# Turning a graph's adjacency by transposing transfers instead of TensorE, in a four-layer graph network

## The chip, the cores and the metric

The kernel runs on one core of one Trainium2 chip. The metric is the device time of one execution in microseconds (us). TensorE (PE) multiplies and transposes into PSUM banks, VectorE (DVE) and ScalarE (ACT) work on tiles, GpSimd (POOL) does small side work, and SyncE (SP) only issues transfers. Each engine runs its own list of instructions in order; semaphores tie them together.

## The reference

Input x holds 32 graphs of 512 nodes with 256 features, and adj 32 matrices of 512 x 512 int32, which here hold only 0 and 1. Four layers run one after the other on each graph, and no graph depends on another:

```python
# --- layer 0 (adj_preln) ---
h = jnp.maximum(_layernorm(x, axis=-1), 0.0)
x = x + _L0_gnn_ref(h, adj, L0_gnn_W, L0_gnn_a)        # graph attention, elu
# --- layer 1 (adj_preln) ---
h = jnp.maximum(_layernorm(x, axis=-1), 0.0)
x = x + _L1_gnn_ref(h, adj, ...)                       # 8-head masked attention
# --- layer 2 (adj_preln) ---
h = jnp.maximum(_layernorm(x, axis=-1), 0.0)
x = x + _L2_gnn_ref(h, adj, ...)                       # edge scores by edge type 1 to 4
# --- layer 3 (adj_preln) ---
h = jnp.maximum(_layernorm(x, axis=-1), 0.0)
x = x + _L3_gnn_ref(h, adj, ...)                       # graph attention
```

Layers 0 and 3 are `softmax(where(adj, leaky(f_i + f_j), -1e9)) @ Wh`; they need the adjacency with columns on the partitions, because the probabilities are made already transposed. Layer 1 and 2 need it row by row.

## The kernel before

A graph's 512 rows stand as four tiles of 128 partitions. Each engine has a hand-laid order (`PE_ORDER`, `DVE_ORDER`, `ACT_ORDER`, `POOL_ORDER`, `SP_ORDER`), a list of steps `(stage, name, args)`. In pass p an engine runs the steps in that order, each for graph p - stage; five passes lead in, 27 run as a loop, and some lead out. So attention of one graph (layer 1) runs beside layer 0 of the next graph and layer 3 of the one before. A stage number is an engine's own: the same work can have stage 1 on one engine and 3 on another.

The work of one graph on TensorE in a steady period: 32 `scores` and 32 `probs_turn` (attention's products and the transposes of its probabilities), 8 `mix`, two `spread`, `output`; `gather` of layer 0 and 3 (8 matmuls each, four each); `turn` (transposing h) of four layers; `project`, `qk`, `v`, `edge`, `edge_turn`, `edge_gather`, and the `census`, a transpose that tells whether any edge type above 1 occurs (if so, `edge_rest` does more work; with these inputs it is skipped). Eight PSUM banks go round in three rings; a step waits until its bank has been read.

The adjacency goes as follows. SP loads it (`load_adj`, L603). POOL's `convert` (L664) limits it to -1 to 5 and writes it as bf16 to `adjc[0]`. DVE's `copy_adjc` (L1005) copies that to `adjc[1]`, which layer 2 reads (`edge_mask`, `count_over_one` L780), and `masks` makes attention's mask from `adjc[0]`. TensorE's `adjacency` step (L1174) transposes `adjc[0]` with 16 matmuls in two steps, and ACT's `adjacency_copy` (L726) takes them out of PSUM to `adjT[0]`, which `adj_apply` of layer 0 (L908) reads. DVE's `copy_adjT` (L1009) copies it to `adjT[1]` for `adj_apply` of layer 3, one period later.

At the handover of layers, a chain runs: `output` (L1122) on TensorE, `output_add` (L998), `stats` (L868) and `moments` (L873 to 876) on DVE, `rstd` on POOL (L655), `relu` on ACT (L701), `turn` on TensorE (L1116), `turn_copy` on ACT (L712); for layer 2 then `edge_scale` (ACT, L688) and `edge`. Layer 0's end is `gather`, `elu_scale` (DVE), `elu_parts` (ACT, L750 and 751), `elu_merge`, `elu_add` (DVE), then stats, moments, rstd, `relu` and `turn` of layer 1. After turn 1 come `qk`, `hi` (ACT), `lo` (DVE), then SP's `part` and `stack` (L608, L618), which bring the heads through DRAM to `qs` and `ks`, and `scores`.

Of the kernel before, what the change touches and what calls it, by code (L numbers as in the profile page):

```python
# [15 lines left out]
P = 128  # L16
F32 = mybir.dt.float32
F16 = mybir.dt.float16
BF16 = mybir.dt.bfloat16
# [18 lines left out]
PE_ORDER = [  # L38
    (1, "scores", 0, 0, 1), (1, "probs_turn", 0, 3, 0), (0, "turn", 0, 0), (2, "project", 3, 2), (1, "scores", 0, 1, 1),
    (2, "project", 3, 3), (1, "scores", 0, 1, 2), (1, "probs_turn", 0, 0, 0), (1, "scores", 0, 3, 1),  # L40
    (2, "project", 3, 0), (1, "probs_turn", 0, 0, 1), (1, "scores", 0, 2, 1), (1, "probs_turn", 0, 2, 0),
    (2, "project", 3, 1), (0, "turn", 0, 1), (1, "probs_turn", 0, 1, 1), (1, "scores", 0, 2, 2), (1, "mix", 0, 0),
    (1, "scores", 0, 3, 2), (1, "scores", 0, 0, 2), (0, "project", 0, 2), (2, "target", 3), (2, "peak", 3),
    (1, "probs_turn", 0, 2, 1), (1, "probs_turn", 0, 1, 2), (1, "probs_turn", 0, 2, 2), (1, "scores", 0, 3, 3),
    (1, "probs_turn", 0, 3, 2), (1, "probs_turn", 0, 3, 1), (0, "project", 0, 3), (1, "scores", 0, 1, 3),
    (1, "scores", 1, 1, 0), (1, "mix", 0, 1), (1, "scores", 1, 0, 0), (1, "scores", 0, 2, 3), (1, "probs_turn", 0, 0, 2),
    (1, "probs_turn", 0, 3, 3), (1, "scores", 0, 0, 3), (0, "project", 0, 0), (1, "probs_turn", 0, 1, 3),
    (1, "scores", 1, 3, 0), (1, "probs_turn", 0, 2, 3), (0, "project", 0, 1), (1, "scores", 1, 1, 1),
    (1, "probs_turn", 0, 0, 3), (1, "scores", 1, 2, 0), (1, "mix", 0, 2), (1, "probs_turn", 1, 1, 0),
    (1, "scores", 1, 3, 1), (1, "probs_turn", 1, 0, 0), (1, "mix", 0, 3), (0, "target", 0), (0, "peak", 0),  # L50
    (1, "probs_turn", 1, 1, 1), (2, "gather", 3, 1), (1, "scores", 1, 0, 1), (1, "scores", 1, 2, 1),
    (1, "scores", 1, 3, 2), (2, "gather", 3, 0), (1, "spread", 0), (1, "probs_turn", 1, 3, 0), (1, "scores", 1, 1, 2),
# [69 lines left out]
]  # L122

POOL_ORDER = [
    (4, "rstd", 2), (3, "rstd", 1), (3, "add_bias"), (2, "rstd", 0), (2, "convert"), (4, "rstd", 3), (3, "edge_clear"),
]

SP_ORDER = [
# [29 lines left out]
class Done:  # L158
# [30 lines left out]
    def first(self, step):  # L189
        return self.nth[step] == 0  # L190
# [1097 lines left out]
```

## Time and profile before

| | |
|---|---|
| Median of three runs | 3180.77 us (3177.84 to 3182.71) |
| Profiled execution, its own time | 3186.38 us |
| Its span, first to last instruction | 3184.5 us |
| TensorE busy | 2932.5 us (92%) |
| DVE busy | 2417.0 us (76%) |
| ACT busy | 2360.5 us (74%) |
| POOL busy | 349.1 us (11%) |

The times in the rows below are microseconds from the span's start. A row of a timeline merges instructions of one kind that follow each other; the length of a row of matmuls holds the tail of the last one, so the distance from one row's start to the next row's is what a step takes of TensorE's time. What stands in brackets is the engine's idle time before the row and who ended it. The steady period shown is one in the middle of the run.

### The profile page before, as it was taken

The page shows a single profiled execution, that of the slowest core. Times are in us where ns is not written, and L with a number is a line of the kernel's source. Part 1 is how long each engine was busy: PE and PEld are TensorE (multiplying, and loading weights), DVE is VectorE, ACT ScalarE, POOL GpSimd, SP SyncE. Part 2 cuts the span into 40 slices and gives each one's busy share as a digit, 9 for nine tenths or more (in the row PEclk, how much of TensorE's full clock was granted, in tenths as well). Part 3 has the DMA queues.
Part 4 walks back from the last instruction along what each step waited for, and adds up shares of the span by engine and source line. Part 5 has one row for each costly group of instructions (what it writes and reads, how often), then busy time and mean ns, then how long its engine had stood idle before and what let it go on. Part 6 is the DMA issues. An engine that isn't in the chain of part 4 may idle for free. (4 is left out here: it accounts for less than half of the span.)

```text
span 3184.5 us, 66580 instructions
## 1 busy us (share of the span) xinstructions
PE 2932.5 (92%) x22132; PEld 2170.2 (68%) x22132; DVE 2417.0 (76%) x6298; ACT 2360.5 (74%) x5314; POOL 349.1 (11%) x364
## 2 busy tenths in 40 slices
PE   4899999999999999999999999999999999999995
PEld 3576666766766776766776667776677776677763
DVE  3687777787787787787787787787777787778763
ACT  2787768887777887777887777887777887777862
POOL 0011110011110011110011110011110011110000
PEclk8999999999999999999999999999999999999997
DMA  2111110111110111110111110111110111110010
GB/s 70 47 54 61 61 43 26 53 59 59 59 48 17 53 59 59 59 51 15 52 59 59 59 49 23 47 58 59 59 59 16 50 53 59 59 59 22 24 47 7
DMA packets 145092, 154.26 MB, mean 48 GB/s; under 512 B 11648, under 2 KB 128640, under 8 KB 145024
## 3 DMA queue, kind: packets, MB, share of 16 engines
q1 hardware_dynamic: 145024, 153.40, 15.5%
q8 instruction: 37, 0.61, 0.1%
q14 instruction: 31, 0.25, 0.0%
HBM read 103.03 MB, written 50.33 MB: 48 GB/s over the span
## 5 line engine op out<-in xcount | busy, mean ns | idle before, releaser
L965 DVE CUSTOM_DVE_ANT_0 row_scores<-bank,mask 128x512 f32<-128x512 f32 x1024 | 691.3, 689 | 270.5 <-issue 190.6
L762 ACT ACTIVATE row_scores<-row_scores,rowmin 128x512 f32<-128x512 f32 x1024 | 741.0, 729 | 3.3 <-DVE rowmin L965 3.1
L1116 PE MATMUL bank<-ident,row_scores 128*128 128x128 f32 x4096 | 596.6, 278 | 29.5 <-ACT attend_probs L771 11.9
L1116 PEld LDWEIGHTS bank<-ident,row_scores 128*128 128x128 f32 x4096 | 465.0, 141 | 153.6 <-issue 66.8
L771 ACT COPY attend_probs<-bank 128x512 f32<-128x512 f32 x768 | 440.6, 590 | 67.5 <-PE bank L1116 59.0
L655 POOL TENSOR_TENSOR rstd<-veps,minus_half 128x4 f32<-128x4 f32 x128 | 129.9, 1015 | 2716.9 <-DVE veps L876 2716.9
L1122 PE MATMUL bank<-ks,qs 96*128 96x512 f16 x1024 | 357.9, 384 | 28.6 <-DVE rowmin L965 14.0
L701 ACT ACTIVATE hs<-xs,norm_bias,rstd 128x256 f32<-128x256 f32 x384 | 198.7, 588 | 163.0 <-POOL norm_bias L658 162.8
L1218 PE MATMUL bank<-attend_probs,values 128*32 128x128 f32 x8192 | 278.3, 277 | 0.2 <-ACT attend_probs L771 0.2
L1122 PE MATMUL bank<-w_scored,hT 128*128 128x258 f32 x1024 | 271.1, 388 | 2.6 <-ACT hT L712 2.5
L1122 PE MATMUL bank<-wh,back_probs 128*128 128x257 f32 x1024 | 245.0, 382 | 9.7 <-DVE back_probs L908 9.7
L1218 PEld LDWEIGHTS bank<-attend_probs,values 128*32 128x32 f32 x8192 | 209.1, 110 | 58.2 <-issue 52.3
L1122 PE MATMUL bank<-hT,ha 128*128 128x512 f32 x512 | 231.0, 604 | 15.4 <-ACT ha L688 15.4
L1122 PE MATMUL bank<-wh,front_probs 128*128 128x257 f32 x1024 | 234.8, 383 | 6.5 <-DVE front_probs L908 6.5
L1122 PE MATMUL bank<-hs,back_probs 128*128 128x256 f32 x1024 | 228.3, 381 | 0.8 <-ACT back_probs L805 0.8
L1122 PEld LDWEIGHTS bank<-wh,back_probs 128*128 128x128 f32 x1024 | 193.4, 191 | 40.8 <-DVE back_probs L908 9.9
L1116 PE MATMUL bank<-ident,hs 128*128 128x128 f32 x1024 | 145.3, 281 | 76.7 <-ACT hs L701 74.8
L1122 PEld LDWEIGHTS bank<-wh,front_probs 128*128 128x128 f32 x1024 | 191.7, 191 | 35.2 <-DVE front_probs L908 6.8
L1122 PEld LDWEIGHTS bank<-hs,back_probs 128*128 128x128 f32 x1024 | 195.9, 191 | 28.2 <-issue 1.2
L1122 PEld LDWEIGHTS bank<-w_scored,hT 128*128 128x128 f32 x1024 | 187.5, 194 | 30.7 <-ACT hT L712 3.6
L762 ACT ACTIVATION_READ_ACCUMULATOR row_scores<-row_scores,rowmin 128x1 f32 x1024 | 206.6, 202 | 0.0
L750 ACT ACTIVATE elu_pos<-bank,rcp 128x256 f32<-128x256 f32 x128 | 60.0, 469 | 189.0 <-DVE rcp L914 189.0
(112 smaller groups left out, 4783.5 us busy)
## 6 DMA issues: line engine op xcount, KB each, us to landing
adj_in<-in_adj SPq DMA_DIRECT2D x32, 1024.0 KB, 7.6
qs<-head_parts SPq DMA_DIRECT2D x192, 128.0 KB, 2.4
ks<-head_parts SPq DMA_DIRECT2D x192, 128.0 KB, 2.7
x_new<-in_x SPq DMA_DIRECT2D x32, 512.0 KB, 3.8
head_parts<-hi SPq DMA_DIRECT2D x64, 256.0 KB, 2.1
head_parts<-lo SPq DMA_DIRECT2D x64, 256.0 KB, 2.4
out<-result SPq DMA_DIRECT2D x32, 512.0 KB, 8.3
result<-in_L_gnn_a SPq DMA_DIRECT2D x4, 128.0 KB, 4.3
```

The source lines that it names most:

```text
L655: nc.gpsimd.tensor_tensor(rstd[:, l], veps[:, l], minus_half[:, :], ALU.pow).then_inc(pool_chain, 1)
L701: last = nc.scalar.activation(hs[i][:, t], x[:, t], ACT.Relu, bias=norm_bias[:, l, t:t + 1], scale=rstd[:, l, t:t + 1])
L750: nc.scalar.activation(elu_pos[:, t], bank[:, 0:D], ACT.Relu, scale=rcp[:, 0, t:t + 1])
L762: nc.scalar.activation(row_scores[:, slot], row_scores[:, slot], ACT.Exp, scale=-1.0, bias=rowmin[:, gr, n:n + 1], accum_out=row_den[:, gr ...
L771: nc.scalar.copy(attend_probs[:, (gr * NT + t) % P_SLOTS, hh], banks[bank_of["probs_turn", gr, hh, t]][:, :]).then_inc(probs_copied[gr].se ...
L965: nc.vector.tensor_tensor_reduce(out=row_scores[:, slot_of(gr, hh, t)], in0=banks[bank_of["scores", gr, hh, t]][:, :], in1=mask[0][:, t], ...
L1116: last = nc.tensor.transpose(bank[:, t * P:(t + 1) * P], src(t), ident[:, :])
L1122: last = nc.tensor.matmul(bank[:, a * width:(a + 1) * width], lhsT, rhs, start=(n == 0), stop=(n == len(sums) - 1))
L1218: last = nc.tensor.matmul(bank[hh * HD:(hh + 1) * HD, t * P:(t + 1) * P], values[:, q, e:e + HD], attend_probs[:, (gr * NT + t) % P_SLOTS, ...
```

## The change

TensorE's `adjacency` steps, ACT's `adjacency_copy` and DVE's `copy_adjc` and `copy_adjT` go. In their place SP issues `turn_adj`, four transposing transfers (128 x 512 bf16 each, one for each row tile of `adjc[0]`), and two plain copies of 512 KB between SBUF tensors, `copy_adjc` and `copy_adjT`. `convert` now also waits for the transposes of the graph before, and its wait for `adjc_copied` is one for a transfer. The bf16 identity `identb` goes. DVE signals at the end of `edge_rest` that it has passed (`rest_passed`), which `copy_adjc` waits for.

```diff
 SP_ORDER = [
-    (1, "load_x"), (2, "part", 0), (2, "stack", 0), (0, "load_adj"), (4, "store"), (2, "part", 1), (2, "stack", 1),
+    (3, "copy_adjT"), (2, "turn_adj"), (1, "load_adj"), (4, "store"), (1, "load_x"), (2, "part", 0), (2, "stack", 0),
+    (2, "copy_adjc"), (2, "part", 1), (2, "stack", 1),
 ]
 POOL_ORDER = [
-    (4, "rstd", 2), (3, "rstd", 1), (3, "add_bias"), (2, "rstd", 0), (2, "convert"), (4, "rstd", 3), (3, "edge_clear"),
+    (2, "rstd", 0), (2, "convert"), (4, "rstd", 3), (3, "edge_clear"), (3, "add_bias"), (3, "rstd", 2), (2, "rstd", 1),
 ]
...
+                    if name == "turn_adj":
+                        ready = converted.count(sp, now.graph)
+                        applied, copied = adj_applied[0].count(sp, now.graph - 1), adjT_copied.count(sp, now.graph - 1)
+                        sp.wait_ge(consts_made, POOL_CONSTS)
+                        sp.wait_ge(converted.sem, ready)
+                        if not isinstance(now.graph, int) or now.graph > 0:
+                            sp.wait_ge(adj_applied[0].sem, applied)
+                            sp.wait_ge(adjT_copied.sem, copied)
+                        for t in range(NT):
+                            if t:
+                                sp.wait_ge(consts_made, POOL_CONSTS)
+                            sp.dma_start_transpose(adjT[0][:, :, t * P:(t + 1) * P], adjc[0][:, t]).then_inc(adjT_ready.sem, 16)
+                    if name == "copy_adjc":
+                        converted.wait(sp, now.graph)
+                        counted.wait(sp, now.graph - 1)
+                        edge_masked.wait(sp, now.graph - 1)
+                        rest_passed.wait(sp, now.graph - 1)
+                        sp.dma_start(adjc[1][:, :, :], adjc[0][:, :, :]).then_inc(adjc_copied.sem, 16)
+                    if name == "copy_adjT":
+                        adj_applied[3].wait(sp, now.graph - 1)
+                        adjT_ready.wait(sp, now.graph)
+                        sp.dma_start(adjT[1][:, :, :], adjT[0][:, :, :]).then_inc(adjT_copied.sem, 16)
...
                     if name == "convert":
                         masks_ready.wait(pool, graph - 1)
                         adjc_copied.wait(pool, graph - 1)
-                        adj_landed.wait_with(pool, graph, consts_chain, 2)
+                        adjT_ready.wait(pool, graph - 1)
+                        adj_landed.wait_with(pool, graph, consts_chain, 1)
```

All of TensorE's, DVE's and ACT's orders are laid out anew; only the adjacency steps leave them. The stretches that matter, of TensorE from the last mix of attention to the end of the list:

```diff
 PE_ORDER = [
...
-    (1, "mix", 1, 2), (1, "probs_turn", 1, 2, 3), (0, "adjacency", 0), (1, "spread", 1), (1, "mix", 1, 3), (1, "census"),
-    (0, "adjacency", 1), (1, "output", 0), (1, "output", 1), (0, "gather", 0, 2), (0, "gather", 0, 0),
-    (0, "gather", 0, 3), (1, "turn", 2, 1), (1, "turn", 2, 0), (0, "gather", 0, 1), (1, "edge", 2), (1, "edge", 3),
-    (1, "edge", 0), (1, "edge", 1), (0, "turn", 1, 0), (0, "turn", 1, 1), (0, "qk", 1), (0, "qk", 0), (0, "qk", 3),
-    (1, "edge_rest"), (1, "edge_turn", 2), (1, "edge_turn", 0), (1, "edge_turn", 3), (1, "edge_turn", 1), (0, "v", 0),
-    (1, "edge_gather", 1), (1, "edge_gather", 3), (1, "edge_gather", 0), (1, "edge_gather", 2), (0, "scores", 0, 1, 0),
-    (0, "qk", 2), (0, "scores", 0, 3, 0), (0, "v", 1), (0, "probs_turn", 0, 1, 0), (0, "scores", 0, 2, 0),
-    (0, "scores", 0, 0, 0), (1, "turn", 3, 1), (1, "turn", 3, 0),
+    (1, "probs_turn", 1, 1, 3), (1, "probs_turn", 1, 2, 3), (1, "mix", 1, 2), (1, "spread", 1), (1, "mix", 1, 3),
+    (1, "output", 1), (1, "output", 0), (0, "gather", 0, 0), (0, "gather", 0, 1), (0, "gather", 0, 3), (1, "census"),
+    (1, "turn", 2, 0), (1, "turn", 2, 1), (0, "gather", 0, 2), (1, "edge", 1), (1, "edge", 0), (1, "edge", 2),
+    (1, "edge", 3), (0, "turn", 1, 0), (0, "turn", 1, 1), (1, "edge_rest"), (0, "qk", 0), (0, "qk", 1), (0, "qk", 2),
+    (0, "v", 1), (0, "qk", 3), (1, "edge_turn", 2), (1, "edge_turn", 0), (1, "edge_turn", 1), (1, "edge_turn", 3),
+    (0, "v", 0), (1, "edge_gather", 0), (0, "scores", 0, 1, 0), (0, "scores", 0, 2, 0), (1, "edge_gather", 1),
+    (0, "scores", 0, 1, 1), (0, "scores", 0, 0, 1), (1, "edge_gather", 3), (0, "scores", 0, 3, 0), (1, "edge_gather", 2),
 ]
```

Of DVE, from layer 3's adj_apply to layer 0's and on to the stats of layer 2 (new order alone; the new order's layer 3 weigh begins at the end of the list):

```python
    (3, "adj_apply", 3, 1), (2, "rowmax", 0, 2, 3), (3, "adj_apply", 3, 2), (3, "weigh", 3, 3), (2, "rowmax", 1, 1, 0),
    (3, "weigh", 3, 0), (3, "adj_apply", 3, 3), (1, "score_max", 0), (3, "adj_apply", 3, 0), (1, "z", 0),
...
    (2, "rowmax", 1, 1, 3), (3, "result", 3), (1, "weigh", 0, 1), (2, "rowmax", 1, 3, 3), (2, "rowmax", 1, 2, 3),
    (1, "weigh", 0, 0), (2, "probs_move", 1, 3, 2), (2, "probs_move", 1, 3, 3), (2, "invert", 1), (3, "result", 2),
    (1, "weigh", 0, 2), (1, "adj_apply", 0, 1), (2, "divide", 1), (1, "adj_apply", 0, 0), (3, "result", 1),
    (1, "adj_apply", 0, 3), (1, "adj_apply", 0, 2), (2, "output_add", 1), (2, "stats", 2, 2), (2, "stats", 2, 3),
    (2, "output_add", 0), (2, "stats", 2, 0), (2, "stats", 2, 1), (2, "moments", 2), (1, "elu_scale", 0),
```

Of ACT, the end of the list (the count of `count_over_one` stood before at the list's begin, ahead of the first `row_exp`):

```diff
 ACT_ORDER = [
...
-    (0, "outer", 0, 2), (1, "spread_copy", 1), (0, "adjacency_copy", 0), (0, "adjacency_copy", 1), (0, "elu_parts", 2),
-    (0, "elu_parts", 0), (1, "relu", 2), (0, "elu_parts", 3), (1, "turn_copy", 2, 1), (1, "turn_copy", 2, 0),
-    (1, "edge_scale"), (0, "elu_parts", 1), (0, "relu", 1), (0, "turn_copy", 1, 0), (0, "turn_copy", 1, 1),
+    (3, "probs_copy", 1, 2, 3), (3, "spread_copy", 1), (3, "count_over_one"), (2, "elu_parts", 0), (3, "relu", 2),
+    (2, "elu_parts", 1), (3, "turn_copy", 2, 0), (3, "turn_copy", 2, 1), (2, "elu_parts", 3), (3, "edge_scale"),
+    (2, "elu_parts", 2), (2, "relu", 1), (3, "edge_rest"), (2, "turn_copy", 1, 0), (2, "turn_copy", 1, 1), (2, "hi", 0),
+    (2, "hi", 1), (3, "edge_exp", 2), (3, "edge_exp", 1), (3, "edge_exp", 3), (3, "edge_exp", 0), (2, "hi", 2),
+    (3, "edge_copy_odd", 1), (2, "hi", 3), (3, "edge_copy_odd", 3),
 ]
```

## Rows read from the trace of the kernel before

**Rows 1.** One period: us, busy of PE, PEld, DVE, ACT, POOL, then clock, DMA share, GB/s

```profile
1515.53:1610.68 95.15, 90.25 (x693) 67.09 (x692) 75.17 (x198) 73.61 (x167) 10.86 (x11) 1.00 0.16 50
```

**Rows 2.** TensorE in order of time: start, length, line, operation, tiles, count, idle before

```profile
1519.97 0.38 PE L1122 MATMUL bank<-ks,qs 96*128 96x512 f16 x1
...
1573.41 0.61 PE L1174 MATMUL bank<-identb,adjc 128*128 128x128 bf16 x8
1573.86 0.61 PE L1116 MATMUL bank<-ident,rden_wide 128*128 128x128 f32 x4
...
1575.40 0.32 PE L1166 MATMUL bank<-ident,over_one 128*128 128x128 f32 x1
...
1576.40 3.69 PE L1122 MATMUL bank<-woT,heads 128*128 128x256 f32 x16 [0.23 <-issue]
1579.93 5.37 PE L1122 MATMUL bank<-wh,front_probs 128*128 128x257 f32 x24
1586.74 1.09 PE L1116 MATMUL bank<-ident,hs 128*128 128x128 f32 x8 [1.45 <-ACT hs L701]
...
1590.01 7.13 PE L1122 MATMUL bank<-hT,ha 128*128 128x512 f32 x16 [0.43 <-ACT ha L688]
1597.18 1.09 PE L1116 MATMUL bank<-ident,hs 128*128 128x128 f32 x8
1599.00 1.98 PE L1122 MATMUL bank<-hT,wkT 128*128 128x512 f32 x4 [0.73 <-ACT hT L712]
1600.82 1.88 PE L1122 MATMUL bank<-hT,wqT 128*128 128x512 f32 x4
1602.53 1.88 PE L1122 MATMUL bank<-hT,wkT 128*128 128x512 f32 x4
1604.68 1.97 PE L1116 MATMUL bank<-ident,edge 128*128 128x128 f32 x16 [0.27 <-ACT edge L799]
1606.48 1.89 PE L1122 MATMUL bank<-wvT,hT 128*128 128x256 f32 x8
```

**Rows 3.** GpSimd's line that converts the adjacency: durations, first and last start

```profile
L664 POOL TENSOR_SCALAR adjc<-adj_in x32: 1894/1895/1895, 27.1 to 2942.9; 128x2048 bf16<-128x2048 int32 x32
```

**Rows 4.** SP's queue in order of time, one graph's stack 0

```profile
1606.82 0.37 SPq L608 DMA_DIRECT2D head_parts<-hi  x1
...
1611.00 1.38 SPq L618 DMA_DIRECT2D ks<-head_parts  x3
```

**Rows 5.** DMA issues of the whole run: transfer, count, KB each, median us to landing

```profile
adj_in<-in_adj SPq DMA_DIRECT2D x32, 1024.0 KB, 7.6
...
ks<-head_parts SPq DMA_DIRECT2D x192, 128.0 KB, 2.7
x_new<-in_x SPq DMA_DIRECT2D x32, 512.0 KB, 3.8
```

**Rows 6.** ACT in order of time, around attention's begin and the layer handover

```profile
1519.89 2.00 ACT L780 ACTIVATE over<-adjc,minus_one 128x2048 bf16<-128x2048 bf16 x1 [2.33 <-DVE adjc L1005]
...
1522.69 0.71 ACT L762 ACTIVATE row_scores<-row_scores,rowmin 128x512 f32<-128x512 f32 x1
...
1583.81 0.47 ACT L750 ACTIVATE elu_pos<-bank,rcp 128x256 f32<-128x256 f32 x1 [0.48 <-DVE rcp L914]
...
1584.62 2.07 ACT L701 ACTIVATE hs<-xs,norm_bias,rstd 128x256 f32<-128x256 f32 x4
...
1590.19 0.47 ACT L751 ACTIVATE elu_exp<-bank,rcp 128x256 f32<-128x256 f32 x1
```

**Rows 7.** DVE in order of time, adjacency, output and stats of layer 2

```profile
1553.18 0.69 DVE L908 SCALAR_TENSOR_TENSOR back_probs<-adjT,back_probs 128x512 f32<-128x512 bf16 x1
...
1577.26 2.50 DVE L908 SCALAR_TENSOR_TENSOR front_probs<-adjT,front_probs 128x512 f32<-128x512 bf16 x4 [0.29 <-ACT adjT L726]
1579.67 1.28 DVE L998 TENSOR_TENSOR xs<-xs,bank 128x512 f32<-128x512 f32 x2
1580.98 1.41 DVE L868 BATCH_NORM_STATS2 stats<-xs 128x6 f32<-128x256 f32 x4
```

## Prediction before the run

> **What bounds the kernel now.** I read the stretches first: a period of the steady loop is 95.15 us, TensorE is busy for 90.25 of it at full granted clock, DVE for 75.17 and ACT for 73.61 [rows 1]. So TensorE's order sets the pace, and what counts is the time from one of its steps to the next. Then TensorE in order of time [rows 2]. Call S the start of layer 1's turn (1597.18; one period earlier 1502.03), and cut the period at the first scores, at the end of the last mix, and at the output projection:
> - turn 1 to first scores: 1502.03 to 1519.97, 17.94 us;
> - attention, first scores to the end of the last mix, where the census starts: 1519.97 to 1575.40, 55.43 us;
> - last mix to output: 1575.40 to 1576.40, 1.00 us;
> - output to the next turn 1: 1576.40 to 1597.18, 20.78 us.
>
> The sum is 95.15. In the last part TensorE waits where the layers hand over: before turn 2 (1.45), before the edge products (0.43), before the key projection (0.73) [rows 2]. There the chain stats, rstd, relu, turn, copy is the path, not TensorE's own work. In attention the stalls are many and small.
>
> How often a saving counts: the 32 conversions of adjacency start between 27.1 and 2942.9 [rows 3]; with fill and drain left out I take 30 periods. In the fill each graph runs alone and the transfers have time; in the drain the last layers are one chain that the change hardly touches. The profiled execution took 3186.38 us, 1.9 more than its span and 5.6 (0.2%) more than the median 3180.77; I subtract savings from the median. About 0.2%, or 6 us, is what a measurement of this kernel can tell from no change.
>
> **The deleted TensorE work.** One adjacency step takes 0.45 us from start to start (1573.41 to 1573.86) [rows 2]; there are two per graph. The first stands in full work and is a gain of 0.45. The second stands with the census between the last mix and the output, which waits for `divide` of that mix: those 1.00 us are the time mix, DVE, output needs anyway. In the new order nothing stands there, so the 1.00 us stays and becomes a visible wait. Gain 0, unless the wait proves shorter than the cover was.
>
> **Turn 1 to first scores.** The new order puts all four qk, both v, the edge turns and one edge gather before the first scores; before it were three qk, one v and four gathers. Slots: turns with the wait for their copy 1.82 (1597.18 to 1599.00); qk 1.71 (1600.82 to 1602.53); edge turns 1.80 (1604.68 to 1606.48); v and a gather are 8 matmuls like half of the output step, 3.53 / 2 = 1.76 (1576.40 to 1579.93) [rows 2]. New: 1.82 + 4 x 1.71 + 2 x 1.76 + 1.80 + 1.76 = 15.74. The wait that could break this is the stack transfer. From the issue of its parts to the last ks in place takes 1606.82 to 1611.00 + 1.38 + 2.7 = 8.3 us [rows 4, 5]. `lo` 1 ends, by an estimate from these slots, at S + 6.9 (turn and copy 1.82, two qk 3.42, then hi and lo, about 0.7 each): the heads are there at S + 15.2, 0.5 before they are wanted. I count 15.74, and up to 1 us more as the bad end.
>
> **Attention.** It loses adjacency 0 (0.45), qk 2 (1.71) and a v (1.76) and gains three edge gathers (5.28): + 1.36. Against that, ACT starts earlier. Before, the 2 us count and its 2.33 us wait for DVE's copy of adjc stood ahead of the first exponential, which came at 1522.69, 2.72 after the first scores [rows 6]. The count now comes after the last spread copy, where ACT gets idle; the first exponential needs only relu 0 and its rowmax, about 1.7 after the first scores. ACT is close to full in attention, so this 1.0 us lead ought to reach TensorE; as DVE's rowmax is also among its releasers I count half, 0.5. New: 55.43 + 1.36 - 0.5 = 56.29. The stalls of the new order can't be read from this trace. Bounds: if all of TensorE's idle 4.90 us of the period went, the saving would be 4.90 + 0.90 = 5.80; above, 1.5 us more stalls than now, about what the handover before turn 2 costs.
>
> **Output to turn 1.** Count from O, the start of output. Before, DVE ended its four adj_apply at 1577.26 + 2.50, O + 3.4, and only then added the outputs; the four stats ended at 1580.98 + 1.41, O + 6.0 [rows 7]. Now three of the adj_apply and one result (about 0.6) stand after `divide` and end at O + 2.4, the first output and its two stats are done under the second output, and the rest is short: second output at O + 3.5, output_add 0.64 (1.28 / 2), two stats 0.7, so O + 4.9 to 5.0 [rows 2, 7]. With one elu_scale moved behind the moments (0.1) the relu comes 1.1 earlier, and turn 2 at 10.34 (1576.40 to 1586.74) - 1.1 = 9.24. TensorE has two outputs, three gathers and the census for 8.9 of that. But then ACT's order loses some: between the turn copies and edge_scale now stands elu_parts 3, 0.81 us (1583.81 to 1584.62 [rows 6]), so the edge products start 3.27 (1586.74 to 1590.01) + 0.81 = 4.08 after turn 2. The next turn waits for relu 1, whose chain begins with the last elu_parts, which stands behind edge_scale: it ends 4.08 + 0.8 after turn 2, and from its end to turn 1 it was 1590.19 + 0.47 to 1597.18, 6.5 [rows 2, 6]: 11.4, where it was 10.44. New: 9.24 + 11.4 = 20.64, a gain of 0.14 in all.
>
> **The transfers.** A copy of 512 KB is not in the trace between SBUF tensors; the nearest row is the load of x, 512 KB, 3.8 us, and its bounds are 2.7 (128 KB) and 7.6 (the 1 MB load) [rows 5]; I take 3.8 + 0.4 to issue. The four transposes have no row at all. If each is like a 128 KB part, four issues of 0.4 and 2.7 to land make 4.3 us; if each takes the 7.6 us of the adjacency load, one after the other, 30 us. I take 8, nearer to the rows of their size. What hides them: SP issues copy_adjT after the last adj_apply of layer 3, and the transposes once that copy has landed; the reader is the first adj_apply of layer 0, which waits for all four. That was 1553.18 + 0.69 to 1577.26, 23.4 us [rows 7], and the new DVE order has four rowmax more in it and one result, one divide and the copy fewer, so it is no shorter. Less 4.2 for the copy, 19.2 us remain: covered. If the cover is gone, DVE stands in `adj_apply`, and behind it `divide` 1, so the output and the whole path.
> Other waits: SP in copy_adjT or turn_adj holds load_adj, the store, load_x, the parts; the first of these that is urgent is load_x, some 25 us later. copy_adjc stands behind stack 0 and holds part 1, whose heads are wanted only in the second half of attention. GpSimd's convert now waits for that copy, with rstd 3 behind it: about S + 13 + 4.2 + 1.9 = S + 19, and moments 3 come after the fourth edge gather, later than S + 21. Nothing. ACT's two adjT copies, DVE's two copies and identb's set-up go at no gain of their own, as both engines have over 19 us of idle in the period.
> By the Trainium skill, Advanced Engine Details and Errata, X-Bar Transpose, transposing transfers on trn2 are as fast as ordinary ones, at 350 to 400 GB/s; by an estimate from that, 0.4 us of moving for each 128 KB, and the sum stays as it is. No row here shows one.
>
> **Sum.** 15.74 + 56.29 + 1.00 + 20.64 = 93.67, so 1.48 less per period; x 30 = 44 us. 3180.8 - 44 = 3137.
>
> **The rivals.**
> 1. *Only the deleted step counts.* The new order stalls as often as the old, and 0.45 x 30 = 14 us remain: 3167; with 1 us of late heads, 0.55 lost per period, 3197. For it: the path is handovers between engines, and DVE and ACT have idle time already. Against: the count in front of ACT's first exponential is a visible delay. 22%.
> 2. *The transposes are late* (slower). Place: first adj_apply of layer 0; it decides from 19.2 / 4 = 4.8 us for each transfer, and the gain is gone at (19.2 + 1.5) / 4 = 5.2. At 7.6 each: (30.4 - 19.2 - 1.5) x 30 = 291 us more, 3472. For it: the transpose sends each row's 2-byte elements to different partitions, which no transfer of this trace does. Against: the DMA engines' share is 0.16 [rows 1], and no other transfer is issued in that stretch. 17%.
> The Trainium skill, DMA: Bandwidth & Descriptors, in the part on the newer chip's fast path, gives 262,144 sequencer cycles for 8,192 tiles of an SBUF to SBUF transpose in earlier generations, 32 each. If a tile were 256 B (the same page, SDMA does more than copy), a 128 KB transfer would be 512 tiles, by an estimate 14 us at the 1.2 GHz that Trainium Kernel Development and Optimization, NeuronCore Architecture, gives SyncEngine: four would take 55, and the kernel about 4,200. No row here shows it.
> 3. *The new order closes the small stalls too*: 3.7 us or more per period, under 3070. 6%.
>
> **How the numbers follow.** Forecast 3137, its own range 3070 to 3165: 55%. Of rival 1, half is still faster by over 0.2%, 7 points are within, 4 slower. Faster 0.55 + 0.06 + 0.11 = 0.72, same 0.07, slower 0.04 + 0.17 = 0.21. The range 3070 to 3195 leaves out rival 3 and nearly all of rival 2.
>
> **What would show it.** Right: a period near 93.7; the first exponential under 2 us after the first scores; no wait of DVE's first layer-0 adj_apply for a DMA; a visible wait of about 0.9 before the output; the edge products 4 us after turn 2; first scores 15.7 after turn 1. Wrong: transposes that land over 19 us after the copy of adjT; scores waiting for ks; or attention longer than 57 us.

## The result, and the profile after

The changed kernel takes 3150.21 us (median; 3148.49 to 3150.55), the one before 3181.74 us beside it on the same chip: ratio 0.9901, 95% interval [0.9884, 0.9918], so 1.0% or 31.5 us less. The profiled execution took 3150.24 us with a span of 3148.4; its span is 36.1 shorter than that of before. The forecast was 44 us less. The profiled execution of before, 3186.38 us, was 4.6 above the 3181.74; those 4.6 are in the 36.1 and not in the 31.5.

Busy time, share of the span and instructions, from the page of after:

```profile
PE 2902.6 (92%) x21620; PEld 2139.3 (68%) x21620; DVE 2375.6 (75%) x6234; ACT 2304.5 (73%) x5250; POOL 348.3 (11%) x362
```

TensorE lost 30 us of its 2932.5, DVE 41, ACT 56. By the row of a period TensorE is busy for 89.61 us instead of 90.25 and idle for 4.71 instead of 4.90. The period of the loop after, with busy PE, PEld, DVE, ACT, POOL, then clock, DMA share and GB/s (answers to [rows 1]):

```profile
1593.36:1687.68 94.32, 89.61 (x677) 66.27 (x676) 73.98 (x194) 71.84 (x164) 10.83 (x12) 1.00 0.21 67
```

TensorE after, in order of time (answers to [rows 2]):

```profile
1579.24 1.09 PE L1132 MATMUL bank<-ident,hs 128*128 128x128 f32 x8
...
1594.96 0.60 PE L1138 MATMUL bank<-ks,qs 96*128 96x512 f16 x2
...
1623.77 1.14 PE L1138 MATMUL bank<-w_scored,hT 128*128 128x258 f32 x4 [0.75 <-ACT wh L751]
...
1651.00 1.08 PE L1225 MATMUL bank<-attend_probs,values 128*32 128x128 f32 x32
1653.01 3.69 PE L1138 MATMUL bank<-woT,heads 128*128 128x256 f32 x16 [0.93 <-issue]
...
1662.58 1.09 PE L1132 MATMUL bank<-ident,hs 128*128 128x128 f32 x8 [0.56 <-ACT hs L734]
...
1666.36 7.13 PE L1138 MATMUL bank<-hT,ha 128*128 128x512 f32 x16 [0.95 <-ACT ha L721]
1673.56 1.09 PE L1132 MATMUL bank<-ident,hs 128*128 128x128 f32 x8
1675.38 1.98 PE L1138 MATMUL bank<-hT,wqT 128*128 128x512 f32 x4 [0.73 <-ACT hT L745]
```

Cut as in the prediction (a mix takes 1.01 from its start to the next step, 1574.39 to 1575.40 before, so the last mix of after ends at 1652.01):

| Stretch of the period, us | before | forecast | after |
|---|---|---|---|
| turn 1 to first scores (1579.24 to 1594.96) | 17.94 | 15.74 | 15.72 |
| attention (1594.96 to 1652.01) | 55.43 | 56.29 | 57.05 |
| last mix to output (1652.01 to 1653.01) | 1.00 | 1.00 | 1.00 |
| output to next turn 1 (1653.01 to 1673.56) | 20.78 | 20.64 | 20.55 |
| sum | 95.15 | 93.67 | 94.32 |

Three of four stretches came within 0.1 us. Attention came 0.76 longer than the sum said, so a period gained 0.83 instead of 1.48. An attention "longer than 57 us" was one of the prediction's own signs of being wrong; at 57.05 it is met, narrowly. ACT and DVE in order of time, around attention's begin and at its end (answers to [rows 6, 7]):

```profile
1596.66 0.71 ACT L786 ACTIVATE row_scores<-row_scores,rowmin 128x512 f32<-128x512 f32 x1
...
1598.59 0.72 ACT L786 ACTIVATE row_scores<-row_scores,rowmin 128x512 f32<-128x512 f32 x1 [0.42 <-DVE rowmin L989]
...
1651.64 2.00 ACT L804 ACTIVATE over<-adjc,minus_one 128x2048 bf16<-128x2048 bf16 x1
```

```profile
1650.49 0.68 DVE L932 SCALAR_TENSOR_TENSOR front_probs<-adjT,front_probs 128x512 f32<-128x512 bf16 x1
1652.22 0.69 DVE L1014 TENSOR_TENSOR heads<-bank,rden 128x512 f32<-128x512 f32 x1 [1.04 <-PE bank L1225]
```

The first exponential (`row_exp`) comes 1.70 us after the first scores, where it was 2.72; the count (`count_over_one`) stands behind attention; the first row product of layer 0 (`adj_apply`, the line at 1650.49) waits for no transfer. Behind it VectorE waits 1.04 us for attention's last mix, which the division (`divide`, the line at 1652.22) reads. The transfers: SP's queue in order of time, then issues with count, KB and median us to landing, then GpSimd's wait (us in all, times, longest) (answers to [rows 4, 5]):

```profile
1626.45 0.47 SPq L637 DMA_DIRECT2D adjT<-adjT  x1
1629.39 5.13 SPq L627 DMA_TRANSPOSE adjT<-adjc  x4
1634.73 0.42 SPq L615 DMA_DIRECT2D adj_in<-in_adj  x1
```

```profile
adjc<-adjc SPq DMA_DIRECT2D x32, 512.0 KB, 3.3
adjT<-adjT SPq DMA_DIRECT2D x32, 512.0 KB, 2.9
...
adjT<-adjc SPq DMA_TRANSPOSE x128, 2.4
```

```profile
POOL adjc L697 <- DMA adjc<-adjc: 30.3, 31, 2.7
```

Four transposes are issued in 5.13 us, and the reader comes at 1650.49, 21.1 us after the first issue. GpSimd's wait for the copy, about 1 us per graph, shows in no stretch: the one behind it is as long as the sum said.

The rest of the gain lies outside the steady loop. From output to output, the third interval, in which VectorE's list enters the loop, went from 99.65 to 96.22 us, the last one from 97.06 to 93.91; the first output came 2.1 us earlier (143.59 to 141.51), and from the last one to the end it took 80.9 instead of 83.6. That is 2.6 and 2.3 beyond a period's own 0.83, and 2.1 and 2.7: nearly 10 us of the 36.1; by the medians, 31.5 less 31 x 0.83, about 6 remain. In the third interval half of the 2.6 is in one wait of TensorE's for VectorE, 2.49 us at 402.31 before, 1.24 at 398.66 after; VectorE stands idle just there, ahead of the first step of its list, for 2.98 us before (to 401.47) and 2.08 after (to 395.33).

### The profile page after: what moved, and what is told of

Same layout as the page of the kernel before. It is cut to its first block, busy times and chain, and to the rows that moved or that the text cites. A ratio compares the mean times of both kernels' runs of the same rounds, so it can differ in the third digit from the quotient of the medians.

```text
span 3148.4 us, 65755 instructions
## 1 busy us (share of the span) xinstructions
PE 2902.6 (92%) x21620; PEld 2139.3 (68%) x21620; DVE 2375.6 (75%) x6234; ACT 2304.5 (73%) x5250; POOL 348.3 (11%) x362
## 4 chain that ended last, share of the span: by engine, by line
PE 65%; ACT 18%; DVE 6%; issue 5%; POOL 3%; ACTq 1%; DVEq 0%; POOLq 0%
PE bank L1138 41%; PE bank L1132 17%; PE bank L1225 6%; ACT attend_probs L795 4%; ACT hs L734 3%; ACT hT L745 3%; POOL rstd L687 2%; ACT back_probs L768 2%; ACT row_scores L786 2%; DVE stats L892 2%; ACT ha L721 1%; DVE attend_probs L999 1%; DVE mv L897 1%; ACT elu_pos L774 1%; ACT elu_exp L775 1%
## 5 line engine op out<-in xcount | busy, mean ns | idle before, releaser
L989 DVE CUSTOM_DVE_ANT_0 row_scores<-bank,mask 128x512 f32<-128x512 f32 x1024 | 682.7, 688 | 265.0 <-issue 180.5
L1132 PE MATMUL bank<-ident,row_scores 128*128 128x128 f32 x4096 | 556.3, 276 | 13.6 <-ACT row_scores L786 2.3
L795 ACT COPY attend_probs<-bank 128x512 f32<-128x512 f32 x768 | 428.1, 589 | 82.5 <-PE bank L1132 63.2
L734 ACT ACTIVATE hs<-xs,norm_bias,rstd 128x256 f32<-128x256 f32 x384 | 200.2, 602 | 174.9 <-POOL norm_bias L690 174.9
L1138 PE MATMUL bank<-hs,back_probs 128*128 128x256 f32 x1024 | 241.5, 379 | 0.8 <-ACT back_probs L829 0.8
L999 DVE COPY attend_probs<-bank 128x512 f32<-128x512 f32 x256 | 173.4, 688 | 37.6 <-PE bank L1132 37.6
L786 ACT ACTIVATION_READ_ACCUMULATOR row_scores<-row_scores,rowmin 128x1 f32 x1024 | 199.3, 195 | 0.0
L1138 PEld LDWEIGHTS bank<-hT,ha 128*128 128x128 f32 x512 | 95.3, 191 | 152.8 <-issue 108.1
```

Of the source, the lines that this page charges most:

```text
L734: last = nc.scalar.activation(hs[i][:, t], x[:, t], ACT.Relu, bias=norm_bias[:, l, t:t + 1], scale=rstd[:, l, t:t + 1])
L786: nc.scalar.activation(row_scores[:, slot], row_scores[:, slot], ACT.Exp, scale=-1.0, bias=rowmin[:, gr, n:n + 1], accum_out=row_den[:, gr ...
L795: nc.scalar.copy(attend_probs[:, (gr * NT + t) % P_SLOTS, hh], banks[bank_of["probs_turn", gr, hh, t]][:, :]).then_inc(probs_copied[gr].se ...
L989: nc.vector.tensor_tensor_reduce(out=row_scores[:, slot_of(gr, hh, t)], in0=banks[bank_of["scores", gr, hh, t]][:, :], in1=mask[0][:, t], ...
L999: nc.vector.tensor_copy(attend_probs[:, (gr * NT + t) % P_SLOTS, hh], banks[bank_of["probs_turn", gr, hh, t]][:, :]).then_inc(probs_moved[ ...
L1132: last = nc.tensor.transpose(bank[:, t * P:(t + 1) * P], src(t), ident[:, :])
```

## The experiments

All kernels here do the whole computation; the one with the turn and both copies in the old order leaves out `copy_adjc`'s wait for `rest_passed`, which no graph needs here, as `edge_rest` is skipped. In the lines of the orders below, what stands as -step- is taken out and +step+ is put in. "Period" is from output to output in the middle of the run; the ratios are to the kernel before (the changed kernel: 0.9901, period 94.32).

| Run | median us | ratio, 95% interval | period |
|---|---|---|---|
| old order, turn by transfers | 3210.88 | 1.0090 [1.0076, 1.0104] | 96.10 |
| the same, banks kept | 3174.01 | 0.9975 [0.9966, 0.9985] | 94.97 |
| old order, turn and copies by transfers | 3218.51 | 1.0108 [1.0093, 1.0124] | 95.7 to 96.6 |
| new order, TensorE turns | 3215.31 | 1.0107 [1.0090, 1.0124] | 96.36 |
| count ahead of the exponentials | 3160.57 | 0.9929 [0.9915, 0.9942] | 94.50 |
| copies on VectorE | 3157.22 | 0.9916 [0.9902, 0.9930] | 94.44 |
| transposes twice | 3153.33 | 0.9912 [0.9897, 0.9927] | 94.32 |
| transposes four times | 3305.78 | 1.0387 [1.0371, 1.0403] | 98.9 |
| gather in the wait | 3169.50 | 0.9963 [0.9949, 0.9976] | 94.85 |
| that, an outer product late | 3170.81 | 0.9965 [0.9951, 0.9978] | 94.86 |
| edge scale first | 3156.95 | 0.9921 [0.9908, 0.9935] | 94.45 |
| features' copy early | 3149.64 | 0.9900 [0.9884, 0.9915] | 94.17 |

**The transfers without the new order.** First the turn alone, in the orders of before:

```diff
 PE_ORDER:   (1, "probs_turn", 1, 2, 3), -(0, "adjacency", 0),- (1, "spread", 1), (1, "mix", 1, 3), (1, "census"),
             -(0, "adjacency", 1),- (1, "output", 0), (1, "output", 1), ...
 ACT_ORDER:  -(0, "adjacency_copy", 0), (0, "adjacency_copy", 1)-
 DVE_ORDER:  (3, "adj_apply", 3, 1), +(2, "copy_adjT"),+ (1, "z", 0), ..., (2, "invert", 1), -(2, "copy_adjT"),- ...
 SP_ORDER:   ..., (2, "part", 1), (2, "stack", 1), +(1, "turn_adj")+
```

> The kernel before with its own orders, and only the turn of the adjacency made by transfers: TensorE's two adjacency steps and ScalarE's two copies of them are out, both copies for the later layers stay on VectorE. Theory A, that the deleted steps count by themselves where they stood in full work: one of two, 0.45 us per period, 30 periods, so 14 us less than before, about 3167. Theory B, that the whole gain of the change comes from its new order: within 3 us of before. Theory C, that the fill, the loop's entry and the drain gain too (in the changed kernel they gave about 10 us of its 36): if that lies in the transfers, 24 us less, about 3157.

It came out 0.9% slower than before, which no theory had: the period is 0.95 longer though 0.9 us of TensorE's work are gone. TensorE's timeline, waits of attention that before did not have (its other five are there in both kernels, to 0.01 us):

```profile
1539.58 0.39 PE L1124 MATMUL bank<-ks,qs 96*128 96x512 f16 x1 [0.63 <-DVE rowmin L967]
...
1569.33 0.82 PE L1124 MATMUL bank<-ks,qs 96*128 96x512 f16 x3 [0.36 <-DVE z_hi L894]
...
1587.60 1.08 PE L1211 MATMUL bank<-attend_probs,values 128*32 128x128 f32 x32 [0.24 <-ACT attend_probs L773]
```

The first is a wait for a bank, which VectorE's row maximum empties. The steps of a ring take its banks in turn, and with two steps gone from the ring of three, every step behind them has another bank, which another step held. To test that, the same kernel with the banks numbered as before, and VectorE's copy in a gap of its own:

```diff
                 ring = RING_OF(name, args)
+                if (name, *args) in (("spread", 1), ("gather", 0, 2)):
+                    in_ring[ring] += 1
...
 DVE_ORDER:  -(2, "copy_adjT"),- (1, "z", 0), ..., (2, "rowmax", 1, 3, 2), +(2, "copy_adjT"),+ (2, "rowmax", 1, 1, 2), ...
```

> The former kernel's orders with only the turn as transfers, as in the run that came out 28 us slower than before, but the result banks of TensorE's steps are numbered as if the two deleted steps still took theirs, and VectorE's copy of the turned adjacency stands in a gap of VectorE 3 us later. Theory A, that the slower time came from the banks (with two steps less the ring of three banks turns differently, and a score step waited 0.63 us for a row maximum that the old numbering had spared it) and from the copy's place (0.36): both waits are gone, and the deleted step counts 0.45 per period: 14 us less than before, about 3168. Theory B, that the transfers themselves cost the time: 20 us or more slower than before again.

Both the 0.63 and the 0.36 are gone, and the kernel is 0.25% faster than before: banks and the copy's place together had cost 1.15% (1.0090 to 0.9975), some 37 us, and not the transfers. No run parts the two; by the trace 0.63 per period was the bank's and 0.36 that of the copy, which stood ahead of `z`. But the deleted step does not bring its 0.45: a period gains 0.18, attention 0.14 of it (55.43 to 55.29). The third wait stays:

```profile
1663.49 1.08 PE L1213 MATMUL bank<-attend_probs,values 128*32 128x128 f32 x32 [0.24 <-ACT attend_probs L775]
```

So about half of the slot had covered ACT's last copy of probabilities. With both copies as transfers too, in the order of the first of these runs:

```diff
 DVE_ORDER:  -(0, "copy_adjc"),-  -(2, "copy_adjT"),-
 SP_ORDER:   (2, "stack", 0), +(1, "copy_adjc"),+ (0, "load_adj"), ..., (2, "stack", 1), +(2, "copy_adjT"),+ (1, "turn_adj")
```

> The former kernel's orders with the turn and both copies as transfers. Against the run that has only the turn as transfers: VectorE loses 2 us or so of copies per period, but the copy of the census mask lands about 1 us after the point where VectorE ended its copy, and ScalarE's count and first exponential of attention wait behind it. Theory A, that ScalarE's begin of attention sets TensorE's end of it: 1 us per period, 30 us slower than the run with the turn alone. Theory B, that ScalarE's begin is made up inside attention: within 5 us of that run.

ACT's count now waits for the transfer, and its first exponential comes 3.84 us after the first scores (1536.64 to 1540.48) instead of 2.72. The whole run is 7.6 us slower (3210.88 to 3218.51), a quarter of what theory A wanted. That is not the price of the 1.1 us alone: VectorE's copies are gone, and with them the waits of 0.63 and 0.36, while TensorE now waits 0.73 in every period for ACT's late `relu`, and up to 0.5 just ahead of it.

```profile
1537.91 2.00 ACT L807 ACTIVATE over<-adjc,minus_one 128x2048 bf16<-128x2048 bf16 x1 [3.69 <-DMA adjc<-adjc]
...
1540.48 0.71 ACT L789 ACTIVATE row_scores<-row_scores,rowmin 128x512 f32<-128x512 f32 x1
```

```profile
1543.30 1.09 PE L1135 MATMUL bank<-ident,hs 128*128 128x128 f32 x8 [0.73 <-ACT hs L737]
```

**The new order without the transposes.** TensorE and ACT have their adjacency steps back, and the bank numbers of all other steps stay, as one number of the ring of three is left out beside the two steps.

```diff
 PE_ORDER:   (1, "probs_turn", 1, 2, 3), +(0, "adjacency", 0),+ (1, "mix", 1, 2), +(0, "adjacency", 1),+ (1, "spread", 1),
 ACT_ORDER:  (3, "spread_copy", 1), +(2, "adjacency_copy", 0), (2, "adjacency_copy", 1),+ (3, "count_over_one"),
 DVE_ORDER:  (1, "weigh", 0, 2), -(1, "adj_apply", 0, 1),- (2, "divide", 1), -(1, "adj_apply", 0, 0),-
             (3, "result", 1), +(1, "adj_apply", 0, 1), (1, "adj_apply", 0, 0),+ (1, "adj_apply", 0, 3), ...
 SP_ORDER:   (3, "copy_adjT"), -(2, "turn_adj"),- ...
```

> The changed kernel's order, but TensorE turns the adjacency again in two steps of 0.45 us near the end of attention, ScalarE copies them behind its last spread copy, and VectorE's first row product of layer 0 stands behind its division and not ahead of it; the copies for the later layers stay transfers. With the run that had the transfers in the old order it parts the change into its order and its transfers. Theory A, that TensorE's slots add up: 0.9 us more per period, and up to 0.6 for ScalarE's copies ahead of the row products: 27 to 45 us slower than the changed kernel, 3177 to 3195. Theory B, that attention's end takes up what one engine does more, as it gave nothing back for what one did less: 0.3 us per period or less, so within 10 us of the changed kernel's 3150, and the order alone has the gain.

Theory A, and more, 65 us and not 27 to 45: a period is 2.04 longer than in the changed kernel. Attention grew by 1.40 (57.05 to 58.45): two slots of 0.45, the wait of 0.38 below, and 0.12. From output to turn 2 it takes 10.22 instead of 9.57; all four row products now stand behind the division and ACT's copies:

```profile
1680.93 0.61 PE L1195 MATMUL bank<-identb,adjc 128*128 128x128 bf16 x8 [0.38 <-ACT attend_probs L800]
...
1685.48 3.69 PE L1143 MATMUL bank<-woT,heads 128*128 128x256 f32 x16 [0.93 <-issue]
...
1695.70 1.09 PE L1137 MATMUL bank<-ident,hs 128*128 128x128 f32 x8 [1.21 <-ACT hs L730]
```

So here the order is a gain with the transfers only. With them the first row product stands in VectorE's wait ahead of the division (1.04 us are left of it, above); without them that wait is 3.05 us. In one placement of each, the turn by transfers alone brings 8 us, the order without it (the copies still transfers) costs 34, both together bring 31.5. Whether TensorE's steps could stand at a cheaper place in the new order was not tried.

**What sets the length of attention.** The runs do not end in one answer: where a wait was taken away, another stood close behind. Five runs on the changed kernel. ACT's count back to attention's begin:

```diff
 ACT_ORDER:  (2, "relu", 0), +(3, "count_over_one"),+ (3, "row_exp", 0, 1, 0), ..., (3, "spread_copy", 1), -(3, "count_over_one"),-
```

> The changed kernel with one step moved back: ScalarE's 2 us count stands ahead of its first exponential of attention again, as before the change. Theory A, the one of the prediction's sum, that half of ScalarE's lead of 1.0 us reaches TensorE: taking away 2.1 us of begin costs 1 us per period, 30 us, about 3180. Theory B, that the lead is lost again inside attention, where ScalarE waits for VectorE's row maxima: within 6 us of the changed kernel, and an attention of 57 us as there.

ACT in order of time; the first scores are at 1600.75:

```profile
1602.45 1.99 ACT L804 ACTIVATE over<-adjc,minus_one 128x2048 bf16<-128x2048 bf16 x1
...
1604.43 0.71 ACT L786 ACTIVATE row_scores<-row_scores,rowmin 128x512 f32<-128x512 f32 x1
```

The first exponential is 2.0 us later (3.68 after the scores instead of 1.70), and attention takes 57.23 instead of 57.05. Of ACT's lead 0.18 / 2.0, a tenth, reaches TensorE; the forecast had half of 1.0. The whole run lost about 9 us (0.9929 against 0.9901), 0.18 per period and the rest outside the loop.

A gather moved out of attention into the wait ahead of the output:

```diff
 PE_ORDER:   (1, "probs_turn", 1, 0, 2), -(2, "gather", 3, 1),- (1, "probs_turn", 1, 3, 2), ..., (1, "mix", 1, 3),
             +(2, "gather", 3, 1),+ (1, "output", 1), ...
 DVE_ORDER:  (1, "adj_apply", 0, 0), -(3, "result", 1),- (1, "adj_apply", 0, 3), (1, "adj_apply", 0, 2), +(3, "result", 1),+
```

> The changed kernel with one gather of layer 3 (1.7 us of TensorE) moved from attention's last third into the visible wait of 0.93 us between the last mix and the output, and its result on VectorE moved behind the row products. Theory A, that this wait is the time that mix, VectorE and output need anyway and that work put in it is free: 0.9 us per period gained, 28 us, about 3122. Theory B, that taking the gather out of attention leaves a stall there of the same size, as ScalarE and VectorE set the pace at its end: within 6 us of the changed kernel, with the stall shown in attention.

Attention lost 1.7 us of TensorE's work and is 0.23 shorter. The wait has moved to where the gather stood:

```profile
1654.16 3.57 PE L1132 MATMUL bank<-ident,row_scores 128*128 128x128 f32 x24 [0.82 <-ACT row_scores L786]
...
1660.27 2.00 PE L1138 MATMUL bank<-wh,back_probs 128*128 128x257 f32 x8
1662.11 2.10 PE L1138 MATMUL bank<-woT,heads 128*128 128x256 f32 x9
```

and the gather fills the old wait and 0.84 more (mix to output 1.84), so it is 0.6% slower than the changed kernel. If ACT's stream sets attention's end, less work on ACT ahead of those exponentials should shorten the 0.82:

```diff
 ACT_ORDER:  (3, "row_exp", 1, 3, 1), -(2, "outer", 0, 0),- (2, "outer", 0, 1), ..., (3, "probs_copy", 1, 2, 3), +(2, "outer", 0, 0),+
 DVE_ORDER:  -(1, "weigh", 0, 0),- ..., (1, "adj_apply", 0, 1), +(1, "weigh", 0, 0),+ (2, "divide", 1),
```

> The run with a gather moved into the wait ahead of the output, which waited 0.82 us in attention's last third for ScalarE's exponentials instead, and now one of ScalarE's outer products (0.71 us) stands behind its last exponentials of attention and not ahead of them; VectorE weighs it behind its first row product of layer 0. Theory A, that ScalarE's stream sets the end of attention: the wait falls from 0.82 to about 0.1, 0.7 us per period less than that run, 21 us, about 3149. Theory B, that another engine paces attention's end: within 6 us of that run's 3170.

It did not: 0.82 again, and the same period. Theory A falls. ACT does the outer product less there and waits for TensorE instead, at the copy of attention's first `spread`:

```profile
1645.51 0.59 ACT L801 COPY rden<-bank 128x512 f32<-128x512 f32 x1 [0.44 <-PE bank L1132]
```

Last the longest wait of attention itself, 0.75 at 1623.77:

```diff
 ACT_ORDER:  +(2, "copy_features", 0, 2),+ (3, "row_exp", 0, 1, 3), -(2, "copy_features", 0, 2),- (3, "row_exp", 0, 2, 3),
```

> The changed kernel with ScalarE's copy of one projected feature tile moved ahead of one exponential. In the changed kernel this copy starts 2 us after its projection, and TensorE's next projection, which needs its bank, waits 0.75 us for it: the longest wait of attention, and one that the old order did not have. Theory A, that this wait is the 0.76 us by which attention came out longer than the sum of the prediction: 0.75 us less per period, 30 periods, 22 us, about 3128. Theory B, that ScalarE's stream paces attention (it runs without a gap to attention's end, and the same exponentials end 52.6 us after the first scores also where TensorE had a gather less to do): TensorE reaches the end earlier and waits there, 0.2 us per period or less, within 6 us of the changed kernel.

That wait is gone, another of 0.28 stands a little earlier, and attention is 0.15 shorter (56.90):

```profile
1622.92 0.65 PE L1132 MATMUL bank<-ident,row_scores 128*128 128x128 f32 x4 [0.28 <-ACT wh L751]
```

The period is 0.15 shorter too (94.17), and the time is that of the changed kernel within the measurement: theory B. No kernel here beats the changed one beyond it.

The copies back on VectorE:

```diff
 DVE_ORDER:  (3, "adj_apply", 3, 0), +(2, "copy_adjT"),+ (1, "z", 0), ..., (1, "lo", 3), +(1, "copy_adjc"),+ (2, "edge_add", 0),
 SP_ORDER:   -(3, "copy_adjT"),- (2, "turn_adj"), ..., -(2, "copy_adjc"),- (2, "part", 1), ...
```

> The changed kernel with both copies of the adjacency back on VectorE, the one of the turned adjacency behind the last row of layer 3, the other behind the last low part; the turn stays a transfer. Theory A, the prediction's, that moving the copies has no price and no gain of its own as VectorE has over 19 us of idle time in a period: within 6 us of the changed kernel. Theory B, that VectorE's row maxima at attention's begin are late because VectorE is the short engine there: 1 us of copy ahead of them costs 1 us per period, 30 us more than the changed kernel.

It costs 0.12 us per period, all of it in attention (57.18), and 5 us in the run: the copies' move is worth next to nothing, as forecast.

**The handover.** In the changed kernel ACT's `relu` of layer 1 (L734) runs from 1671.43 to 1673.51, and TensorE goes from the edge products to turn 1 at 1673.56 without a wait, so the two end together there. The next run takes them apart; a preparation is one `elu_parts`.

```diff
 ACT_ORDER:  (3, "turn_copy", 2, 1), -(2, "elu_parts", 3),- (3, "edge_scale"), +(2, "elu_parts", 3),+ (2, "elu_parts", 2),
```

> The changed kernel with ScalarE's scale of the edges moved ahead of one of its preparations of the next features, which the change had put in front of it (0.8 us). Theory A, the prediction's chain, that the next turn waits for the chain of the last preparation and its normalization, which stands behind both: the edge products come 0.8 earlier, the next turn does not, and the time is within 6 us of the changed kernel. Theory B, that the edge products set the next turn: 0.8 us per period, 24 us faster, about 3126.

```profile
1667.23 7.13 PE L1138 MATMUL bank<-hT,ha 128*128 128x512 f32 x16 [0.36 <-ACT ha L721]
1675.16 1.09 PE L1132 MATMUL bank<-ident,hs 128*128 128x128 f32 x8 [0.79 <-ACT hs L734]
```

The edge products come 0.59 earlier (3.19 after turn 2 instead of 3.78), and the next turn then waits 0.79 that it did not before. Theory A: the chain of the last preparation sets it. The turn itself comes 0.13 later (20.68 after the output instead of 20.55), as that chain now starts later, and so the period is 0.13 longer (94.45).

**When transposes are late.** Sets of four, each after the former has landed:

```diff
+                        for k in range(2):          # 4 in the second run
                             for t in range(NT):
+                                if k and not t:
+                                    sp.wait_ge(adjT_ready.sem, landed)
                                 sp.dma_start_transpose(...)
```

> The changed kernel with the four transposing transfers made twice, the second set after the first has landed. In the changed kernel one set takes 7.5 us from first issue to the last landing and the reader, the first row product of layer 0, comes 13.6 us after that. Theory A, that the transposes are covered by that slack: 15.1 us for two sets, which end 6 us ahead of the reader, so within 6 us of the changed kernel. Theory B, that the transfers disturb others on their way (they double the transposes' share of the transfer engines): 20 us or more slower.

> The changed kernel with the four transposing transfers made four times, each set after the one before has landed. Four sets take 4 x 7.5 = 30 us, the slack of three further sets is 13.6, so the reader waits about 9 us, and about 1 of it VectorE had spare there. Theory A, the prediction's rival of late transposes with its place, the first row product of layer 0: 8 us per period, 30 periods, 240 us slower than the changed kernel, with a wait for the transfer at that step. Theory B, that the wait is hidden by the other work of attention's end: under 60 us slower.

Twice: the period is 94.32, to the hundredth that of the changed kernel, so theory A. Four times, SP and then VectorE:

```profile
1613.50 23.98 SPq L633 DMA_TRANSPOSE adjT<-adjc  x16
```

```profile
1638.61 0.69 DVE L938 SCALAR_TENSOR_TENSOR front_probs<-adjT,front_probs 128x512 f32<-128x512 bf16 x1 [3.91 <-DMA adjT<-adjc]
```

The wait is at the step that the rival named. From first issue to last landing the four sets took 25.1 us (1613.50 to 1638.61), 6.3 for one set and not the 7.5 of my expectation, and the reader was ready 21.2 after the first issue. The 3.91 of wait cost 4.56 per period (98.88): 2.87 ahead of the output, 1.69 between output and turn 2. That it is 155 us more than in the changed kernel and not 240 comes from the shorter set: the wait is 3.91 and not 9.

## Why the prediction was right, and where not

- **First stretch, turn 1 to scores:** 15.74 by slots, 15.72 measured. The heads came in time.
- **Attention:** the step that failed is "ACT is close to full in attention, so this 1.0 us lead ought to reach TensorE [...] I count half, 0.5". The slots were right (55.43 + 1.36 = 56.79); instead of 0.5 off, 0.26 came on top. The lead was there, and ACT lost it again in waits for VectorE and TensorE: from the first exponential to the last spread copy it was busy 50.64 of 54.94 us, where it had been 50.19 of 52.49. Moving ACT's begin by 2.0 us changes attention by 0.18. 0.76 x 30 = 23 us of the forecast went here. What sets attention's length instead stays open: the longest wait taken away gave 0.15, a whole gather taken out 0.23.
- **The deleted step:** its 0.45 was counted whole, as standing "in full work". In the old order with its banks kept it brings 0.18, for about half of it had covered a copy of ACT. In the new order two such steps cost 65 us, but with the row products in another place, so their own worth there is not parted.
- **Fill and drain** were counted at nothing. They gave nearly 10 us of the profiled 36.1, some 6 by the medians, and so hid part of the miss, by luck: 0.83 x 30 alone would be 25 us, not 31.5. The cheaper entry goes with the new order: there the third interval is 1.9 to 2.4 us above the period, also where TensorE turns the adjacency (1.92), and with the old orders 2.6 (transfers, banks kept) to 4.5 (before). The run with four sets, whose waits for the transfers differ there, is left out. Why the first output and the end come earlier is not settled; over the kernels run here the last interval differs from the period by -1.6 to +2.4 us without a pattern, so part of it may be chance of the layout.
- **Mix to output** was right: 1.00, as a visible wait of 0.93. That it was free for other work was not: the gather put there opened a wait of 0.82 at its old place.
- **Output to turn 1:** 20.64 forecast, 20.55 measured, in part by luck, as the misses have opposite signs: turn 2 came at 9.57 and not 9.24, the edge products 3.78 after it and not 4.08, and from there it took 7.20 to turn 1 and not 7.3. That relu 1's chain holds the turn is shown by the run with the edge scale first; in the changed kernel the edge products end at the same moment.
- **The transfers** were hidden as said: 19.2 us were reckoned, 21.1 were there, and a set takes 6.3 where 8 were taken. So the rival of late transposes would decide at 21.1 / 4 = 5.3 us each, and each took 1.6; with four sets its wait did come, at the place that it named.
- **Rival 1** gave the deleted step 14 us by itself; it brings 8, and that only with the banks kept and the copy in a gap. The 31.5 measured lie between this rival and the forecast.

The Trainium skill, Advanced Engine Details and Errata, X-Bar Transpose, calls transposing transfers as fast as ordinary ones. The trace agrees in the landing, 2.4 us against 2.4 for an ordinary 128 KB of heads (`qs`), but not in the issue, 1.26 us against 0.42. Nor does it show the 350 to 400 GB/s that the section expects: 512 KB in 6.3 us are some 83 GB/s, with 5.13 us of that passing at the issue. The prediction's estimate of 14 us for each, from figures of the Trainium skill, DMA: Bandwidth & Descriptors, with a tile read as 256 B, is contradicted: each took 1.6 us.

## What to carry to other kernels

In an order that is laid out tightly over three engines, several chains end together. Work added to TensorE's attention counted in full or more (0.9 us of slots cost 1.40). Work or waits taken from there paid a fifth or less (0.75 gave 0.15, 1.7 gave 0.23), as the next wait stood right behind. A shift on the other engines hardly reached TensorE either way: 2.0 us of ACT's begin are worth 0.18, VectorE's two copies 0.12. That holds for the new order; in the old one 1.1 us of ACT's begin showed as a wait of 0.73. So sum up the slots of a moved step, but don't credit a lead on an engine until you have followed who waits for it to the end. And when a step goes from a list that hands out buffers in turn, the new numbering can cost more than the step brings (here a wait of 0.63 against 0.18): keep the old numbering in the first run.

## What the runs showed of the hardware

SP's line of the transposes in the changed kernel, durations of an issue in ns (least, median, most), first and last start:

```profile
L627 SPq DMA_TRANSPOSE adjT<-adjc x128: 1198/1264/2237, 29.1 to 2953.7; - x128
```

A transposing transfer of 128 x 512 bf16 holds SP's queue for 1.26 us, where three ordinary ones of 128 KB take 1.27 together. Making the transposes twice left the period as it was, so their traffic disturbed nothing that sets the period. A copy of 512 KB between SBUF tensors landed in 2.9 and 3.3 us, less than the load of x at 3.8. The adjacency's load landed in 5.5 us instead of 7.6 and the 512 KB store in 2.9 instead of 8.3, in an order where the store is issued 19.6 us behind the load and no longer 0.7. It is so in all the runs: in the four kernels of the old orders the load takes 6.8 to 9.1 and the store 7.4 to 9.8, in the ten of the new order 5.3 to 5.5 and 2.9 to 3.2. That the two held each other up in the queues is the likely reason; no run moved the store alone.
